# Attention with routed experts on one core: probabilities times values in fp32 instead of fp16 halves

**Profiler page.** The page is one execution under the profiler, slowest core; times in us unless marked ns, Lnnn a source line. Parts: engine busy times, 40 slices in busy tenths (PEclk is TensorE's granted clock), DMA queues, the critical chain, the costliest instruction groups (busy, mean ns, idle before and its releaser), DMA issues.

```text
span 237.1 us, 4693 instructions
## 1 busy us (share of the span) xinstructions
PE 181.2 (76%) x1504; PEld 138.3 (58%) x1504; DVE 187.0 (79%) x510; ACT 157.0 (66%) x307; POOL 140.8 (59%) x148
## 2 busy tenths in 40 slices
PE   0754955867799866858656979976699999998952
PEld 0543843657467654647555856854468877885831
DVE  4799999996589999897988997799969557737741
ACT  8897899984799887876412764682375765747531
POOL 1736569976288889786511364542275765646670
PEclk9998599995789999795555699997999999999997
DMA  6940150522014000000000042303033173135401
GB/s 213 353 153 1 46 90 1 88 49 49 1 27 72 5 1 5 0 4 0 0 3 0 26 157 73 110 6 134 0 116 109 31 227 102 48 94 183 151 20 44
DMA packets 29784, 16.55 MB, mean 70 GB/s; under 512 B 18784, under 2 KB 25088, under 8 KB 29760
## 3 DMA queue, kind: packets, MB, share of 16 engines
q1 hardware_dynamic: 29760, 16.25, 24.2%
HBM read 12.90 MB, written 1.18 MB: 59 GB/s over the span
## 4 chain that ended last, share of the span: by engine, by line
DVE 46%; PE 26%; issue 11%; POOL 10%; DMA 2%; ACT 2%; SPq 1%; POOLq 1%; DVEq 0%
PE ps L1168 6%; DVE mx L817 6%; PE ps L1169 5%; PE ps L1170 5%; DVE yt L835 5%; DVE x2n L853 5%; POOL Gl L534 4%; POOL rs L469 3%; DVE G L964 3%; DVE U L957 3%; PE ps L1092 2%; DVE gt L931 2%; DVE stat L842 1%; POOL rstd L462 1%; DMA QM<-mneg 1%
## 5 line engine op out<-in xcount | busy, mean ns | idle before, releaser
L534 POOL TENSOR_TENSOR Gl<-G,Gh 128x512 fp32r<-128x512 f32 x36 | 51.9, 1454 | 42.1 <-ACT Gh L686 41.5
L686 ACT CAST Gh<-G 128x512 fp32r<-128x512 f32 x36 | 22.3, 619 | 29.7 <-DVE G L964 27.5
L514 POOL TENSOR_TENSOR shared<-shared 128x1024 f16<-128x1024 f32 x16 | 34.1, 2129 | 10.3 <-ACT shared L639 9.9
L957 DVE SCALAR_TENSOR_TENSOR U<-ps,pb,sil 128x512 f32<-128x512 f32 x32 | 23.9, 746 | 16.9 <-POOL Gl L534 13.0
L674 ACT ACTIVATE sil<-ps,pb 128x512 f32<-128x512 f32 x36 | 24.7, 687 | 10.2 <-PE ps L1170 9.7
L964 DVE TENSOR_TENSOR G<-W,U 128x512 f32<-128x512 f32 x32 | 26.5, 829 | 5.0 <-DMA W<-c_rows 4.0
L817 DVE TENSOR_REDUCE mx<-ps 128x8 f32<-128x512 f32 x32 | 20.9, 688 | 5.3 <-PE ps L1066 5.0
L631 ACT ACTIVATE shared<-ps 128x512 f32<-128x512 f32 x32 | 18.0, 595 | 5.7 <-PE ps L1092 5.3
L1168 PE MATMUL ps<-x2h,w3h 128*128 128x512 f32 x36 | 14.9, 414 | 6.0 <-DVE U L957 5.9
L469 POOL TENSOR_TENSOR rs<-rt 128x256 f32<-128x256 f32 x16 | 11.6, 725 | 11.0 <-DVE rt L782 10.7
L1168 PE MATMUL ps<-Gh,w2h 128*128 128x512 f32 x36 | 15.2, 421 | 3.7 <-POOL Gl L534 3.7
(11 more groups left out here) (141 smaller groups left out, 565.4 us busy)
## 6 DMA issues: line engine op xcount, KB each, us to landing
W<-c_rows SPq DMA_DIRECT2D x64, 128.0 KB, 2.9
QM<-stq SPq DMA_DIRECT2D x16, 128.0 KB, 2.8
shared<-in_w SPq DMA_DIRECT2D x3, 576.0 KB, 6.2
xs<-in_x SPq DMA_DIRECT2D x4, 256.0 KB, 5.1
cs<-in_ctx SPq DMA_DIRECT2D x4, 256.0 KB, 3.5
out<-ob SPq DMA_DIRECT2D x4, 256.0 KB, 3.1
pa<-in_a SPq DMA_DIRECT2D x1, 512.0 KB, 3.8
QM<-mneg SPq DMA_DIRECT2D x16, 4.0 KB, 1.8
```

The source lines that it names most:

```text
L514: g_.tensor_tensor(Pl[:, i % 2], P32[:, i % 2], Ph[:, i % RP], ALU.subtract).then_inc(pl_ready, 1)
L534: g_.tensor_tensor(Gl[:, u % 2], G32[:, u % 2], Gh[:, u % 3].bitcast(F32), ALU.subtract) \
L957: v_.scalar_tensor_tensor(out=dst[:, u % 2], in0=bank(pair_of(u)[0] + 1), scalar=pb[:, B_B3 + j:B_B3 + j + 1], in1=sil[:, u % 2], op0=ALU. ...
```

**Starting point.**

| | before |
|---|---|
| time, median of 2 executions | 241.4 us (240.16 to 242.64) |
| profiled execution, its own time | 238.95 us |
| its span in the profile | 237.1 us |
| granted TensorE clock, mean | 0.885 |
| busy: DVE | 187.0 us (79%) |
| busy: PE | 181.2 us (76%), weight loads 138.3 us |
| busy: ACT | 157.0 us (66%) |
| busy: POOL | 140.8 us (59%) |
| chain that ended last, by engine | DVE 46%, PE 26%, issue 11%, POOL 10% |
| values on PE (three lines, 128 products each) | 11.9 + 11.8 + 11.8 us busy |
| low halves of the probabilities on POOL | 34.1 us (16 of 2129 ns) |
| high halves of the probabilities on ACT | 16.7 us (16 of 1046 ns) |

**Reference program.**

```python
def xattn(query, key, value, Wq, Wk, Wv, Wo):
    q, k, v = (einsum('btc,oc->bto', a, w) for a, w in ((query, Wq), (key, Wk), (value, Wv)))
    q, k = apply_rope(q), apply_rope(k)
    # heads apart: (b, h, t, d)
    scores = einsum('bhqd,bhkd->bhqk', q, k) / sqrt(D)
    attn = softmax(scores)
    y = einsum('bhqk,bhkd->bhqd', attn, v)          # the product that the change touches
    return einsum('btc,oc->bto', y, Wo)

def ffn(x):
    weights, idx = _gate(x, gate_w, gate_b)         # two of 16 experts, softmax weights
    combine = (one_hot(idx, E) * weights[..., None]).sum(1)
    h = silu(x @ We1 + be1) * (x @ We3 + be3)       # every expert
    y = (combine * (h @ We2 + be2)).sum(experts)
    return y + silu(x @ ws1 + bs1) * (x @ ws3 + bs3) @ ws2 + bs2

x = x + xattn(layernorm(x), ctx, ctx, Wq, Wk, Wv, Wo)
x = x + ffn(layernorm(x))
```

**Change tried.** The probabilities stay in fp32 (`P32`, now three buffers instead of two), the values are stored in fp32 (`Vb`), and each of the 128 products is one fp32 matmul instead of three fp16 ones. The operations that formed the fp16 halves (`hi_probs` on ACT, `lo_probs` on POOL, `lo_values` on DVE) go, with their semaphores.

```diff
-        Vh = sb("Vh", [P, T, NP, VB], F16)
-        Vl = sb("Vl", [P, T, NP, VB], F16)
+        Vb = sb("Vb", [P, T, NP, VB])
...
-            def lo_probs(i):
-
-                pool.wait_ge(ph_ready, i + 1)
-                if i >= 2:
-                    pool.wait_ge(pv_done, i - 1)
-                g_.tensor_tensor(Pl[:, i % 2], P32[:, i % 2], Ph[:, i % RP], ALU.subtract).then_inc(pl_ready, 1)
...
-                if i >= 2:
-                    act.wait_ge(pl_ready, i - 1)
-                a_.activation(P32[:, i % 2, 512 * hb:512 * hb + 512], bank(hb), ACT.Exp).then_inc(exp_ready[hb], 1)
-
-            def hi_probs(i):
-
-                for hb in range(2):
-                    act.wait_ge(exp_ready[hb], i + 1)
                 if i >= RP:
                     act.wait_ge(pv_done, i - RP + 1)
-                a_.copy(Ph[:, i % RP], P32[:, i % 2]).then_inc(ph_ready, 1)
+                a_.activation(P32[:, i % RP, 512 * hb:512 * hb + 512], bank(hb), ACT.Exp).then_inc(exp_ready[hb], 1)
...
-            def hi_values(i):
+            def store_values(i):
...
-                    dst = Vh[rows, i].rearrange("p n (b h w) -> p n b h w", b=BT, w=VW)
-                    v_.tensor_copy(dst[:, :, b, :, 0:D], src).then_inc(vh_ready, 1)
-
-            def lo_values(i):
...
-                    v_.tensor_tensor(lo[:, :, b, :, 0:D], src, hi[:, :, b, :, 0:D], ALU.subtract) \
-                      .then_inc(vl_ready, 1)
+                    dst = Vb[rows, i].rearrange("p n (b h w) -> p n b h w", b=BT, w=VW)
+                    v_.tensor_copy(dst[:, :, b, :, 0:D], src).then_inc(vb_ready, 1)
...
             def values(i):
 
-                pe.wait_ge(pl_ready, i + 1)
+                for hb in range(2):
+                    pe.wait_ge(exp_ready[hb], i + 1)
...
-                    t_.matmul(o, Ph[:, i % RP, c], Vh[:, i, n], start=True, stop=False)
-                    t_.matmul(o, Ph[:, i % RP, c], Vl[:, i, n], start=False, stop=False)
-                    last = t_.matmul(o, Pl[:, i % 2, c], Vh[:, i, n], start=False, stop=True)
+                    last = t_.matmul(o, P32[:, i % RP, c], Vb[:, i, n], start=True, stop=True)
                 last.then_inc(pv_done, 1)
```

More of the change, by code:

```diff
@@ L88 @@
     "silu": 43, "negate_m": 17, "store_turned": 1, "exp_logits": 35, "exps1": 23, "exps0": 23,
-    "store_y": 48, "hi_probs": 23, "store_x1": 27, "store_yT": 26, "store_x2": 30, "store_stacks": 7,
+    "store_y": 48, "store_x1": 27, "store_yT": 26, "store_x2": 30, "store_stacks": 7,
     "weights_hi": 10, "hi_parts": 4, "hi_g": 44, "zero_qm": 0, "store_cT": 42,
     "route2": 36, "norm": 0, "rotate": 3, "find_max": 16, "divide": 25, "route4": 37, "norm2": 29,
-    "hi_values": 3, "nstats": 2, "route3": 36, "gated": 43, "route1": 35, "lo_values": 3, "residual": 49,
+    "store_values": 3, "nstats": 2, "route3": 36, "gated": 43, "route1": 35, "residual": 49,
     "read_logits": 33, "route0": 34, "stats2": 27, "route5": 37,
-    "lo_g": 47, "lo_probs": 26, "add_rotated": 3, "lo_parts": 5, "lo_x2": 33, "deviation2": 30, "dev": 2,
+    "lo_g": 47, "add_rotated": 3, "lo_parts": 5, "lo_x2": 33, "deviation2": 30, "dev": 2,
     "weights_lo": 12,
@@ L134, in program @@
         x2f = sb("x2f", [P, RB, P])
-        shared = sb("shared", [P, max(3 * J * P + K_N, 3072 + 512 * RP)])
+        shared = sb("shared", [P, max(3 * J * P + K_N, 1024 * RP)])
         pk = shared[0:2 * E, 3 * J * P:3 * J * P + K_N]
         wraw = [shared[:, n * J * P:(n + 1) * J * P] for n in range(3)]
-        P32 = shared[:, 0:2048].rearrange("p (s m) -> p s m", s=2)
-        Ph = shared[:, 2048:2048 + 512 * RP].bitcast(F16).rearrange("p (s m) -> p s m", s=RP)
-        Pl = shared[:, 2048 + 512 * RP:3072 + 512 * RP].bitcast(F16).rearrange("p (s m) -> p s m", s=2)
+        P32 = shared[:, 0:1024 * RP].rearrange("p (s m) -> p s m", s=RP)
         stk = sb("stk", [P, G, NS, TG * P], F16)
@@ L205, in program @@
         ex_zero = sem("ex_zero")
-        vh_zero = sem("vh_zero")
-        vl_zero = sem("vl_zero")
+        vb_zero = sem("vb_zero")
         consts = sem("consts")
@@ L221, in program @@
         lo_ready = sem("lo_ready")
-        vh_ready = sem("vh_ready")
-        vl_ready = sem("vl_ready")
+        vb_ready = sem("vb_ready")
         stackT_done = sem("stackT_done")
@@ L234, in program @@
         exp_ready = [sem(f"exp_ready{n}") for n in range(2)]
-        ph_ready = sem("ph_ready")
-        pl_ready = sem("pl_ready")
         pv_done = sem("pv_done")
@@ L490, in _ @@
             for b in range(BT):
[L491 to L497, removed]
+                pool.wait_ge(vb_zero, 1 + b)
+                ones = Vb[S * b:S * b + S].rearrange("p t n (b h w) -> p (t n) b h w", b=BT, w=VW)
+                g_.memset(ones[:, :, b, :, D], 1.0).then_inc(vb_zero, 1)
+            pool.wait_ge(vb_zero, 1 + BT)
             def weights(i):
@@ L539, in _ @@
                     lo_g(u)
-                for i in tile_at(s, "lo_probs"):
-                    lo_probs(i)
                 for i in tile_at(s, "add_rotated"):
@@ L557, in _ @@
             a_ = nc.scalar
-            a_.memzero(Vh[:].rearrange("p t n w -> p (t n w)").bitcast(F32)).then_inc(vh_zero, 1)
-            a_.memzero(Vl[:].rearrange("p t n w -> p (t n w)").bitcast(F32)).then_inc(vl_zero, 1)
+            a_.memzero(Vb[:].rearrange("p t n w -> p (t n w)")).then_inc(vb_zero, 1)
             act.wait_ge(loaded_a, 16)
@@ L722, in _ @@
                     store_y(n)
-                for i in tile_at(s, "hi_probs"):
-                    hi_probs(i)
                 for i in tile_at(s, "store_x1"):
@@ L783, in rotate @@
                                  sin.rearrange("p (m w) -> p m w", w=2), ALU.mult).then_inc(rot_done, 1)
-            def hi_values(i):
+            def store_values(i):
                 dve.wait_ge(qkv_done, i + 1)
                 if i == 0:
-                    dve.wait_ge(vh_zero, 1 + BT)
+                    dve.wait_ge(vb_zero, 1 + BT)
                 for b in range(BT):
@@ L991, in _ @@
                     norm2(i)
-                for i in tile_at(s, "hi_values"):
-                    hi_values(i)
+                for i in tile_at(s, "store_values"):
+                    store_values(i)
                 for g in next_group_at(s, "nstats"):
@@ L1001, in _ @@
                     route(r, 1)
-                for i in tile_at(s, "lo_values"):
-                    lo_values(i)
                 for n in chunk_at(s, "residual"):
@@ L1035, in project @@
                     pe.wait_ge(rot_done, 2 * (i - 1))
-                    pe.wait_ge(vl_ready, BT * (i - 1))
+                    pe.wait_ge(vb_ready, BT * (i - 1))
                 t_.matmul(bank(2 + i % 2)[:, 0:C], xcT[:, i % 2, 0:P], wq, start=True, stop=True)
@@ L1097, in values @@
             def values(i):
-                pe.wait_ge(pl_ready, i + 1)
+                for hb in range(2):
+                    pe.wait_ge(exp_ready[hb], i + 1)
                 if i == 0:
-                    pe.wait_ge(vl_ready, BT * T)
+                    pe.wait_ge(vb_ready, BT * T)
                     pe.wait_ge(stk_ready, T)
```

**Outcome.** The kernel now needs 5.4% more time.

The changed kernel is slower: 254.8 us median of 11 executions (252.16 to 279.01) against 241.08 us of 10 for the kernel before (240.06 to 244.45), a ratio of 1.054 (95% interval 1.0496 to 1.0584). A ratio in this document compares the shorter executions of each kernel; the longer ones, among them the one profiled with the result (278.49 us, the clock at its lower level through the whole attention stage), are left out of it.

A forecast was written before the change was run, and what follows sets the result against it. The prediction took the attention steps from 89 to 112 us to be bound by a loop through one PSUM bank. It summed 241.4 - 3 (before attention) + 6 (attention) to 244 us, range 236 to 252.

The forecast's parts named there:

- ahead of the first division: Before the attention stage: DVE loses 9.4 us of low values, but ACT is busy, so only 3 us are gained.
- first four steps: Attention, 67 to 78 us: DVE alone sets 2.5 to 3.2 us a step; values and division in series would set 3.3: +2.5 us.
- next three: Attention steps from 78 to 89 us: they stay at DVE's 3.5 us.
- six steps bound by the loop: Attention, 89 to 112 us: a turn of 3.84 us becomes 4.1 to 4.3 us, about +2.5 us over six steps.
- last two steps: End of the attention stage, where the granted clock is 0.5: they may lose 1 to 2 us.
- behind the last division: The expert stage after attention: it stays as it was.
- The loop: Attention, 89 to 112 us: values, division, logits, scores, next values through one PSUM bank; one turn takes 3.84 us.
- The price at the full clock: Attention: eight two-pass fp32 products cost an estimated 1.7 us in place of 0.62, 1.1 us more a turn.
- What sets a pass: Attention products on PE: single-pass wide products start 0.10 us apart, bound by their weight load; an fp32 product is two passes.
- The removals: POOL and ACT work, mostly beside the attention loop; without POOL's subtraction the division comes about 0.8 us a turn earlier.
- The other side that was named: fp32 weight loads hide behind the products, DVE's relief carries through both stages, ending at 235 us; chance of faster 0.23.

**Why the prediction was wrong.**

The main cause: an fp32 product loads its weights in two slow passes, so that a tile's products take 1.80 us instead of 0.62 on the loop of every attention step, and behind the 11th division the changed stage runs at the lower of the two clock levels, 1.2 instead of 2.4 GHz, where the same products take 3.43 us. With the support operations dropped but the three fp16 products kept, the kernel took 229.4 us; with the fp32 products it takes 254.8. By two profiles (spans 228.3 and 250.6 us) the products cost 22.3 us: 8.2 us over ten steps at the full clock, and 14.1 us over the last five, which the changed kernel ran at the lower level. When 60 fp16 products of 512 columns were added, six in each of ten steps, which do nothing but keep TensorE at work, the clock stayed at 1.00, those five steps fell from 31.95 to 22.49 us, and five of ten executions came back to 1.0023 of the time before (the other five to 248.64 to 250.91 us). So in that profile 9.5 us of the loss are the clock, shown by a run. Why the clock fell is not shown.

The forecast's terms, beside what the profiles of the two kernels (spans 237.1 and 250.6 us) show between the divisions of the tiles:

| part | forecast, us | measured, us |
|---|---|---|
| ahead of the first division | -3 | 63.22 - 67.90 = -4.7 |
| first four steps | +2.5 | 14.39 - 11.46 = +2.9 |
| next three | 0 | 10.98 - 9.47 = +1.5 |
| six steps bound by the loop | +2.5 | 32.68 - 23.48 = +9.2 |
| last two steps | +1 to 2 | 11.46 - 10.12 = +1.3 |
| behind the last division | 0 | 117.84 - 114.71 = +3.1 |

Point by point:

- *The step that failed* is the "+2.5 us over the six steps", a turn of 4.1 to 4.3 us for each. That is a price at the full clock; the forecast expected the lower level only in the two steps behind them, as in the profile of the kernel before, and did not ask whether the change could move it. In the changed kernel the clock fell at 102 us, behind the 11th division, and stood at 0.50 until 143 us. So the first three of the six turns took 3.40, 4.40 and 4.39 us, near the forecast, and the last three 6.79, 6.79 and 6.91: 20.49 us at a mean clock of 0.53, against 12.13 us before. With the clock held at 1.00 by six wide products a step, these three took 14.05 us, added work included. The six steps cost 6.7 us more than forecast, the largest part of the 10 us by which the two profiles (13.5 us apart) exceed the forecast's 3.
- *The two last steps* at the lower level cost 1.3 us, within the 1 to 2 that were forecast: they ran at 0.5 in both kernels.
- *The loop* of values, division, logits, scores and next values was the right place to look. In the changed kernel the chain of work follows it turn by turn, and the division waits 25.9 us for the products.
- *The price at the full clock*, 1.7 us a tile in place of 0.62, and a turn of 4.1 to 4.3 us, was nearly right: 16 passes took 1.80 us, and a turn 4.40. With the fp16 products kept a turn was 3.19 us; 1.18 us more for the fp32 products gives 4.37. The first four steps were forecast at 3.3 us and took 3.41, 3.40, 3.85 and 3.73. The three behind them, which the forecast left to DVE and unchanged, lost 1.5 us; in two of them the division now waits for PE's products, 0.26 and 1.14 us.
- *What sets a pass*: the weight load was assumed, and the runs agree. With 72 columns a pass took 0.117 us, with 36 it took 0.112, so the columns do not set it; with half as many loads, and as many columns, the kernel took 0.9487 of the time before, though part of that is a higher clock. In the Trainium skill, "TensorE: Matmul & The Clock Gate", section "Weight-path perf modes — Fast Weight Load (FWL) and DoubleRow", the fast load of 128 weights is not given to FP32. The traces agree: 24 fp16 products with their loads took 0.62 us, 0.026 us each.
- *The removals* were sized a little low ahead of the attention stage, 3 us against 4.7, and a little high in it: 0.8 us a turn from the second normalization, which indeed fell from 932 ns on average to 348, where with fp16 products kept a turn fell from 3.84 to 3.19 us. Dropping them with fp16 products kept gave 0.9465 of the time before. The Trainium skill, "SBUF — State Buffer", section "SBUF: two separate sides", describes GpSimd and certain VectorE operations as taking turns on one port pair, the later one blocked for the whole instruction; the trace fits, 1.89 us beside a subtraction of 2.13 us, and 0.35 with it gone, but no run here changed that operation alone.
- *The other side that was named*, loads hidden behind the products and 235 us, did not occur: twice the columns a load left the pass as it was, and the division waited for the products.

Left open: why the time from the last division to the end grew by about 3 us (114.7 to 117.8). It did so with the fp16 products too (117.5), so it does not need the fp32 product. It lies in the experts: from the start of their first product to the end the three profiles have 105.7, 108.8 and 108.6 us, at a mean clock of 0.95, 0.91 and 0.91. That points to the clock again, but each figure is one execution, and nothing was changed to test it.

**What to carry to other kernels.**

Price a change of number format by the count and kind of weight loads, not by the count of products: one fp32 product of few columns is two slow loads and here cost more than three fp16 products with fast ones. Then ask what the change does to TensorE's clock before using any duration at the full clock: a stage that stands at the lower level pays nearly double for everything on TensorE (here 3.43 us instead of 1.80 for a tile's products). And separate what a change removes from what it adds: here the removals alone were worth 5% and hid behind the product.

**What the runs showed of the hardware that was not expected.**

The lower clock does not show in PE's busy time: from 100 to 140 us the changed kernel's page counts PE busy for 36.11 of 40 us at a mean clock of 0.53, and the kernel with six wide products a step 36.73 of 40 us at 1.00. Before it fell, at 102 us, PE had worked from 92 us on in turns of 4.40 us with one gap of 0.77 us each. It went up again only as the experts' products of 512 columns began: the first two start 0.57 and 0.43 us before the next (141.81, 142.38, 142.81 us), those from 143.15 us on 0.23 us. In the long execution profiled with the result it stayed at 0.50 from 60 to 170 us, with PE counted busy for all of the first 50 us. The Trainium skill, "TensorE: Matmul & The Clock Gate", section "What's actually happening", says that activity releases the throttle and ties the level to how busy the PE has been. The run with wide products agrees, since the level held at 1.00 with them; but busy time as the profile counts it cannot be the measure, for it was nearly equal at both levels. What in the wide products holds the clock was not separated, and it does not hold alike in every execution: with six of them a step the time varied from 240.97 to 250.91 us, with three from 240.25 to 259.5.
